# Mamba layers, ternary FFN, attention and experts in one kernel: two sums per tile instead of three, the decay to a chunk's end read from the exponentials, and calls in another order

### What is the reference?

```python
dt = jax.nn.softplus(dt + dt_bias)
A = -jnp.exp(A_log)
dA = jnp.exp(dt * A)

def step(state, inputs):
    dA_t, dt_t, x_t, B_t, C_t = inputs
    state = dA_t[:, :, None, None] * state + (dt_t[:, :, None] * x_t)[..., None] * B_t[:, None, None, :]
    y_t = jnp.einsum('bhpn,bn->bhp', state, C_t)
    return (state, y_t)
...
y = y + Dp * xh; y = y * jax.nn.silu(z)
y = y * jax.lax.rsqrt(jnp.mean(y * y, -1, keepdims=True) + EPS) * rms_w
return y @ out_w.T
```

### What was edited?

The sum with `low` per tile is gone (two sums, `decay` has two planes). `decayed` takes the decay to the chunk's end from the last column of `L`, so it waits for `L`, and `between` waits until `decayed` of two chunks earlier has read `L`. Some semaphores are split in two, with the same meaning. From the first chunk on, many calls of TensorE, VectorE, ScalarE and GpSimd stand in another order; the calls are the same, except for the number of `stay_warm`.

```diff
-        decay = ring("decay", 2, [P, 3, NC, NH])
+        decay = ring("decay", 2, [P, 2, NC, NH])
...
-        p_dt, p_sums = turns[0][:, 0:NC * NH], turns[0][:, 0:3 * NC * NH]
+        p_dt, p_sums = turns[0][:, 0:NC * NH], turns[0][:, 0:2 * NC * NH]
...
             def decayed(g):
 
-                n, c = divmod(g, NC)
                 at(pool, gt_free, g + 1)
-                if c == 0:
-                    pool.wait_ge(decay_ready, n + 1)
-                v.tensor_tensor(xdec[g % 2][:, :, :], xdt[g % 2][:, :, :], heads(decay[n % 2][:, 1, c, :]), ALU.mult)\
+                at(pool, L_ready, g + 1)
+                v.tensor_tensor(xdec[g % 2][:, :, :], xdt[g % 2][:, :, :], heads(L[g % 2][:, :, Q - 1]), ALU.mult)\
                     .then_inc(xdec_ready, 1)
...
-                    v.tensor_tensor(faded[:, :, :], state[:, :, :], heads(decay[n % 2][:, 2, c, :]), ALU.mult)\
+                    v.tensor_tensor(faded[:, :, :], state[:, :, :], heads(decay[n % 2][:, 1, c, :]), ALU.mult)\
                         .then_inc(faded_ready, 1)
...
# GpSimd's list, one stretch
-            masked(4)
-            decayed(4)
             decayed(5)
+            masked(5)
+            fade(5)
             decayed(6)
-            steps(7)
-            fade(5)
-            masked(5)
+            fade(6)
+            steps(8)
             masked(6)
...
-                for k, w in enumerate((tri, low, ones)):
+                for k, w in enumerate((tri, ones)):
                     last = mm(p_sums[:, k * NC * NH:(k + 1) * NC * NH], w, a[n % 2][:, :, :].rearrange("p c h -> p (c h)"),
                               start=True, stop=True)
...
# TensorE's list, two stretches
+            chunk_front(3)
+            sums(1)
             differences(3)
-            sums(1)
             project_out(0)
-            chunk_front(3)
             chunk_back(2)
             turn_y(1)
+            differences(4)
...
             att_start()
             stay_warm(turns[1])
+            stay_warm(turns[1])   (12 more such lines)
             att_out(0)
-            stay_warm(turns[1])   (7 such lines)
             att_out(1)
...
             def between(g):
                 at(act, diff_full, g + 1)
                 at(act, mt_ready, g - 1)
+                at(act, xdec_ready, g - 1)
                 f(L[g % 2][:, :, :], p_diff[:, :, :], ACT.Exp).then_inc(L_ready, 1)
...
# ScalarE's list, one stretch
             tables("gelu")
-            squares(12)
             gelu(0, 0)
             gelu(0, 1)
+            age_rows()
             gelu(0, 2)
             gelu(0, 3)
-            squares(13)
             tables("natural_log_exp")
+            squares(12)
             gated_rstd(12)
...
# VectorE's list, one stretch
-            gate_own(0)
+            past_values()
+            gate_own(0)
+            gate_own(1)
-            past_values()
             out_own(0)
-            scan_own(7)
-            gate_own(1)
+            out_own(1)
```

More of the change, by code:

```diff
@@ L241, in program @@
         (mixk_ready, mixv_ready, vt_full, vt_ready, keys_full, ew_raw, ew_ready, gathered, prod_step, am_ready, prev_step, prev_ready,
-         xo_step, own_mix_ready, k_full, r_full, kw_full, bv_ready, eu_ready, ev_ready, er_raw, clipped,
-         prods_ready, run_ready, ab_ready, gate_ready, inv_ready, oatt_ready, att_step,
+         xo_step, own_mix_ready, k_full, r_full, kw_full, bv_ready, eu_ready, ev_ready, er_raw, keep_set, clipped,
+         prods_ready, run_ready, ab_ready, gate_ready, lden_ready, inv_ready, oatt_ready, att_step,
          x3_ready) = sems("mixk mixv vt_f vt keys_f ew_raw ew gathered prod_st am prev_st prev xo own_mix k_f r_f kw_f bv eu ev "
-                                     "er_raw clipped prods run ab gate_o inv oatt att_st x3")
+                                     "er_raw keep clipped prods run ab gate_o lden inv oatt att_st x3")
         (x3T_full, x3T_ready, logits_full, ex_ready, chain, w_ready, rden_ready, ages_ready, g_full, g_read, u_full, u_read, c_full, c_read,
-         s4_ready, y4_ready) = sems(
-            "x3T_f x3T logits_f ex chain w rden ages g_f g_read u_f u_read c_f c_read s4 y4")
+         moe_step, s4_ready, y4_ready) = sems(
+            "x3T_f x3T logits_f ex chain w rden ages g_f g_read u_f u_read c_f c_read moe_st s4 y4")
         late = ((watt[:, :, :], "watt"), (wvn[:, :, :], "wvn"), (dk, "dk"), (dcol[:, :], "dcol"), (ages, "ages"),
@@ L427, in _ @@
             gated_wout(0)
+            carried_taps(0)
             gated_wout(1)
@@ L430, in _ @@
             decayed(0)
+            fade(1)
+            masked(1)
             decayed(1)
-            carried_taps(0)
-            masked(1)
+            decayed(2)
+            steps(4)
             masked(2)
-            fade(1)
+            steps(5)
             fade(2)
-            steps(4)
-            decayed(2)
+            masked(3)
             decayed(3)
-            masked(3)
             fade(3)
+            masked(4)
             fade(4)
-            steps(5)
+            decayed(4)
             steps(6)
-            masked(4)
-            decayed(4)
+            steps(7)
             decayed(5)
+            masked(5)
+            fade(5)
             decayed(6)
-            steps(7)
-            fade(5)
-            masked(5)
+            fade(6)
+            steps(8)
             masked(6)
-            steps(8)
-            fade(6)
             masked(7)
+            add_input(0)
             carried_taps(1)
             decayed(7)
-            add_input(0)
+            steps(9)
             fade(7)
-            steps(9)
             steps(10)
             masked(8)
+            steps(11)
             decayed(8)
+            masked(9)
+            fade(9)
             decayed(9)
-            steps(11)
-            fade(9)
-            masked(9)
             decayed(10)
+            masked(10)
             add_input(1)
-            masked(10)
             fade(10)
+            steps(12)
             masked(11)
+            decayed(11)
+            steps(13)
             fade(11)
-            decayed(11)
-            steps(12)
-            steps(13)
+            decayed(12)
             steps(14)
             masked(12)
+            steps(15)
             fade(12)
-            decayed(12)
-            steps(15)
             masked(13)
+            decayed(13)
             masked(14)
-            decayed(13)
+            decayed(14)
             fade(13)
@@ L859, in _ @@
             project_z(1, 1)
+            chunk_front(4)
+            turn_y(2)
             chunk_back(3)
-            turn_y(2)
-            chunk_front(4)
             project_out(2)
-            differences(4)
+            differences(5)
+            chunk_front(5)
+            chunk_back(4)
             turn_y(3)
-            chunk_front(5)
+            chunk_front(6)
             project_out(3)
-            differences(5)
-            chunk_front(6)
-            chunk_back(4)
+            differences(6)
@@ L871, in _ @@
+            turn_y(4)
+            chunk_back(5)
             turn_in(2)
-            differences(6)
+            project_out(4)
+            chunk_front(7)
             project_dt(2)
+            project_x(2, 0)
+            project_x(2, 2)
             project_x(2, 1)
[L875 to L878, removed]
             differences(7)
-            chunk_front(7)
             chunk_back(6)
+            turn_y(5)
             differences(8)
-            project_out(4)
@@ L884, in _ @@
             sums(2)
+            project_out(5)
             chunk_back(7)
-            turn_y(5)
+            mean_weight(1)
+            turn_y(6)
             project_z(2, 0)
-            project_out(5)
-            mean_weight(1)
             project_z(2, 1)
-            turn_y(6)
+            project_out(6)
             chunk_front(8)
-            project_out(6)
             differences(9)
+            turn_y(7)
             chunk_front(9)
-            turn_y(7)
+            project_out(7)
@@ L897, in _ @@
+            chunk_front(10)
+            differences(10)
             chunk_back(8)
-            chunk_front(10)
-            project_out(7)
-            differences(10)
+            turn_in(3)
+            chunk_back(9)
+            project_x(3, 1)
             turn_y(8)
-            chunk_back(9)
-            turn_in(3)
-            project_out(8)
[L905 to L909, removed]
+            project_x(3, 0)
@@ L910, in _ @@
+            project_dt(3)
+            chunk_front(11)
+            differences(11)
+            project_x(3, 2)
+            project_out(8)
             chunk_back(10)
+            project_z(3, 0)
             turn_y(9)
-            project_x(3, 2)
+            project_z(3, 1)
+            differences(12)
             project_out(9)
+            chunk_front(12)
+            turn_y(10)
             chunk_back(11)
-            project_z(3, 0)
-            turn_y(10)
-            project_z(3, 1)
+            sums(3)
@@ L925, in _ @@
             project_out(11)
```

(228 more changed lines are left out.)

102 lines of the change are left out of this document (44 added, 58 removed).

### What does the profiler show before the change?

One profiled execution on the slowest core, in us unless ns is written; L12 is line 12 of the kernel. 1 busy time (PEld: TensorE's weight loads), 2 busy tenths in 40 slices (PEclk: granted clock), 3 DMA queues, 4 the chain that ended last, 5 costly groups with the idle time before them and its releaser, 6 DMA issues.

```text
span 200.6 us, 3525 instructions; the slowest of 8 cores (198.0 to 200.6 us)
## 1 busy us (share of the span) xinstructions
PE 186.5 (93%) x1116; PEld 146.9 (73%) x1116; DVE 155.6 (78%) x445; ACT 128.7 (64%) x308; POOL 90.4 (45%) x124
## 2 busy tenths in 40 slices
PE   7799999999999999999899999999999899678990
PEld 3556868867678886776699765878777699577880
DVE  3478589868799679985888986537769989985983
ACT  2257987986659948888663556925468359924440
POOL 4045577465679647739489400870015323400000
PEclk9969999999999999999999999999999999999998
DMA  5799990000000000000000000000000000000000
GB/s 85 188 261 292 233 340 29 0 3 2 0 0 3 2 0 3 2 0 0 0 5 0 0 0 3 0 0 0 5 2 0 0 3 0 0 0 3 0 0 26
DMA packets 3704, 7.47 MB, mean 37 GB/s; under 512 B 1507, under 2 KB 1763, under 8 KB 3559
## 3 DMA queue, kind: packets, MB, share of 16 engines
q1 hardware_dynamic: 3687, 7.26, 13.4%
HBM read 7.12 MB, written 0.13 MB: 36 GB/s over the span
## 4 chain that ended last, share of the span: by engine, by line
PE 68%; DVE 15%; ACT 9%; DMA 3%; issue 3%; SPq 1%; DVEq 0%; ACTq 0%
PE p_y L608 5%; PE p_diff L576 5%; PE turn L553 5%; PE turn L731 4%; PE p_ds L613 3%; PE p_out L632 3%; DMA x<-in_x 3%; PE p_y L601 2%; ACT L1172 2%; PE turn L569 2%; PE turn L718 2%; PE p_gt L586 2%; PE p_ds L809 2%; DVE w L1802 2%; PE p_gt L676 2%
## 5 line engine op out<-in xcount | busy, mean ns | idle before, releaser
L1567 DVE SCALAR_TENSOR_TENSOR acc<-turn,par,acc 128x511 f32<-128x511 f32 (+2 forms) x36 | 26.2, 744 | 3.7 <-ACT acc L1125 3.3
L311 POOL TENSOR_TENSOR st<-a,cst 128x512 f32<-128x512 f32 x16 | 17.5, 1102 | 17.2 <-DVE a L1552 11.0
L336 POOL TENSOR_TENSOR mt<-gm,L 128x512 f32<-128x512 f32 x16 | 20.4, 1273 | 10.0 <-DVE gm L1575 6.0
L397 POOL TENSOR_TENSOR w<-run,w 128x512 f32<-128x512 f32 x8 | 10.6, 1327 | 30.0 <-DVE run L1796 30.0
L1172 ACT ACT_TABLE_LOAD x16 | 20.5, 1283 | 0.3
L576 PE MATMUL p_diff<-st,cst 128*128 128x512 f32 x32 | 16.6, 602 | 0.1
L608 PE MATMUL p_y<-xdt,mt 128*128 128x64 f32 x128 | 16.1, 268 | 0.0
L608 PEld LDWEIGHTS p_y<-xdt,mt 128*128 128x128 f32 x128 | 15.6, 192 | 0.0
L553 PE MATMUL turn<-u,win 128*128 128x512 f32 x24 | 13.7, 665 | 0.4 <-DVE raw L1540 0.4
L345 POOL TENSOR_TENSOR xdec<-xdt,decay 128x256 f32<-128x256 f32 x16 | 10.2, 642 | 6.8 <-DVE btok L1577 6.8
L1138 ACT ACTIVATE L<-p_diff 128x512 f32<-128x512 f32 x16 | 9.5, 591 | 4.1 <-PE p_diff L576 3.9
(11 more groups left out here) (291 smaller groups left out, 535.5 us busy)
## 6 DMA issues: line engine op xcount, KB each, us to landing
watt<-in_watt SPq DMA_DIRECT2D x1, 1536.0 KB
win<-in_win SPq DMA_DIRECT2D x2, 322.0 KB, 4.9
x<-in_x SPq DMA_DIRECT2D x2, 256.0 KB, 4.4
wvn<-in_wvn SPq DMA_DIRECT2D x1, 512.0 KB
wo<-in_wo SPq DMA_DIRECT2D x1, 512.0 KB
gproj<-in_gproj SPq DMA_DIRECT2D x1, 512.0 KB
uproj<-in_uproj SPq DMA_DIRECT2D x1, 512.0 KB
dproj<-in_dproj SPq DMA_DIRECT2D x1, 512.0 KB
```

Of the source, the lines that this page charges most:

```text
L311: v.tensor_tensor(st[g % 2][:, :, :], a[n % 2][:, c, :].unsqueeze(2).broadcast_to([P, NH, Q]), tri.unsqueeze(1).broadcast_to([P, NH, Q]), ...
L336: v.tensor_tensor(mt[g % 2][:, :, :], gm[g % 2][:, :].unsqueeze(1).broadcast_to([P, NH, Q]), L[g % 2][:, :, :], ALU.mult).then_inc(mt_read ...
L397: v.tensor_tensor(w4[f_][:, 2:, 1:], run[f_][:, :, 0:OWN], w4[f_][:, 2:, 1:], ALU.add).then_inc(ab_ready, 1)
L1567: v.scalar_tensor_tensor(acc[:, j, late:], turns[XBANK[i]][:, 0:TT - late], par[:, l, w:w + 1], acc[:, j, late:], ALU.mult, ALU.add).then_ ...
```

### How fast was the old version?

| what | value |
| --- | --- |
| time, median of 3 runs | 201.68 us (200.56 to 202.12) |
| the profiled execution | 202.43 us |
| its span on the slowest core (6) | 200.6 us (198.0 to 200.6 on the 8 cores) |
| PE busy | 186.5 us (93%) |
| DVE busy | 155.6 us (78%) |
| ACT busy | 128.7 us (64%) |
| POOL busy | 90.4 us (45%) |
| PE's share of the chain that ended last | 68% |

### Faster or slower?

Run time went down by 0.57%.

| | before | after |
| --- | --- | --- |
| time, median of 12 runs | 201.32 us | 200.1 us |
| ratio after to before | | 0.9943 (0.9921 to 0.9965) |
| the profiled execution | 202.43 us | 199.97 us |
| its span on the slowest core | 200.6 us (core 6) | 198.0 us (core 3) |
| spans of the 8 cores | 198.0 to 200.6 us | 195.7 to 198.0 us |

The account below looks back on a forecast made before the run. The prediction took TensorE as the limit in the Mamba stage and VectorE's gating and output products as the chain in the attention's end. 201.7 - 0.8 (sums) - about 0.5 (reordering) = 200.4 us, range 197.4 to 203.9 us.

Parts of the forecast that it names:

- the new order: Reordered calls, mainly in the Mamba stage: about 0.5 us gained, at best TensorE's small gaps of 1.3 us.
- Four sums fewer are worth 0.76 us: Mamba stage, TensorE: a third of each tile's sums removed saves 0.19 us a tile, 0.76 us for four tiles.
- The scaling of x can no longer run ahead, but most of the wait is hidden: Mamba stage, GpSimd: scaling stays 613 ns, tied to the exponentials; TensorE's masked-tile products hide most of a 0.61 us wait.
- strongest way to the other side: Mamba stage: TensorE waits 0.61 us for scaled x in about half of 16 chunks, 205.8 us; over 1% slower: 0.21.
- The reordering can at best take out TensorE's gaps, 1.3 us between 22 and 110 us: TensorE, 22 to 110 us: reordering can remove at most its small gaps, 1.3 us in all; about 0.5 us counted.
- In the attention's end VectorE's total does not change, so nothing is gained: Attention's end: the chain is VectorE's gating and output products, total unchanged; added warming products counted at nothing.

### Why the time was as predicted, and which steps of the prediction were wrong

The time forecast, 200.4 us, is close to the 200.1 us measured, but by luck. The forecast gain of 1.3 us was made of 0.8 us for the four sums and 0.5 us for the new order. Measured on cores whose clock stayed up, the sums are worth 0.3 us and the rest 2.1 us, and half of the 2.4 us was then lost to a fallen clock, which the forecast did not have. The small term was too large, the large one too small, and the missing one made up for the difference.

**What made the kernel faster, and what took half of it back.** Measured on cores whose clock did not fall, from the first product that sums the decays within a chunk to the last output, the change gains 2.4 us (182.9 to 180.5 us). The order of the calls behind the Mamba stage brings 2.0 us of it: with only that order put back, 182.5 us. The Mamba stage, two sums and new order together, brings the other 0.5 us (1.96 and 0.46 us before rounding). The kernel's time is that of its slowest core, though, and there only 1.2 us arrive (201.32 to 200.1 us). A mean clock of 0.992 or less, the mark of a fall within the work, stands on 26 of 96 cores of the changed kernel's runs, against 12 of 272 before, and such a core ended 1.7 us later (median spans 198.0 and 196.3 us); 11 of the 12 runs compared had at least one. In the profiled execution of the changed kernel the clock fell from 2.4 to 1.2 GHz for 3.4 us on three cores, each time behind sixteen products with one moving column. With these products made 128 columns wide and nothing else changed, none of 48 cores fell, the cores took 180.5 to 180.7 us, as the changed kernel's undisturbed ones did (180.5 to 180.6 us), and the kernel took 198.6 us, ratio 0.9881 (0.9861 to 0.9901) to the kernel before.

**"Four sums fewer are worth 0.76 us": too large.** The size was taken from a third of the 0.57 us that six passes took on the chain, times four. With the third sum alone put back into the changed kernel the undisturbed cores took 0.3 us more (180.8 against 180.5 us). The first tile's sum was free: the first product of a chunk started as early with it as without. A place on the chain of waits in one tile does not make all four count.

**"The scaling of x can no longer run ahead, but most of the wait is hidden": true only with the new order.** With everything but the new order the kernel took 211.84 us, ratio 1.0511 (1.0456 to 1.0565), 10 us slower than before. GpSimd's list had the scaling of chunk 6 ahead of the masking of chunk 5. It had been ready early from the table of decays; tied to the exponentials it stood 7.04 us, and TensorE waited 4.32 us for the masked tile behind it, after which its clock fell too. With each scaling set right behind its own masking the waits of TensorE for GpSimd were gone, and the kernel took 204.67 us, still 1.4 us more on undisturbed cores than before; there two VectorE operations, now begun while GpSimd worked, took 0.85 and 0.73 us longer. The prediction named a wait of TensorE for the scaling as its strongest way to the other side, but priced it at 0.61 us a chunk, the length of the scaling. What was paid is the time until the scaling's input came, and the masking behind it in GpSimd's list paid it too. The new order had first to pay for the change; only then came its own gain.

**"The reordering can at best take out TensorE's gaps, 1.3 us between 22 and 110 us": the bound held in the Mamba stage, but not for the reordering as a whole.** Two sums and new order together brought 0.5 us there. The other 2.0 us of the gain lay behind it, where the forecast expected nothing.

**"In the attention's end VectorE's total does not change, so nothing is gained": wrong.** The work is the same, its duration is not. VectorE was 155.3 to 155.6 us busy before and 153.6 to 153.8 us after, by core. A clip, which keeps the values of a tile between two bounds, of 128 x 512 elements took 1.48 us where the median of the eight is 0.41 us: it began 0.07 us after a GpSimd operation and ended 0.28 us after that one's end. In the new order it begins 0.16 us before that operation and takes 0.40 us. With the old order behind the Mamba stage and two of GpSimd's operations held back until two such clips were done, these took 0.43 instead of 1.48 and 0.42 instead of 1.07 us, two others that GpSimd now met took 0.6 and 0.2 us longer, and the undisturbed cores gained 0.9 us (182.5 to 181.6 us), as much as the clips together had become shorter (0.96 us). So 0.9 of the 2.0 us are shown to be such collisions. The rest was not isolated. From the old order behind the Mamba stage to the new one, VectorE's own clips take 1.10 us less in all, its clips of the weights 0.31 us and its gates 0.53 us; that adds up to 1.94 us and fits the whole 2.0 us, but beyond the 0.9 us it is argued, not shown. The Trainium skill, "GPSIMD Engine Reference", section "Specifications", says that GpSimd's SBUF interfaces are shared with VectorE and that they contend where VectorE's instruction is in a two-port mode or has two SBUF inputs; the trace agrees that the two engines slow each other, with 1.48 against 0.40 us; in which mode the clip ran no trace here shows.

**The step that was missing: the clock.** The profiled rows before showed a clock of 1.00 from 22 to 110 us, and I took that as given. On one core of the changed kernel it was 0.50 of full speed from about 107 to 110.5 us, right behind sixteen one-column products, and the next sixteen products took 3.41 instead of 1.95 us. The Trainium skill, "TensorE: Matmul & The Clock Gate", section "The HAM clock gate", says that a hardware monitor sets the clock to 1.2 or 2.4 GHz by how busy the array has recently been. The trace agrees with the two levels; by its busy times TensorE was busy all along (1.00 of each microsecond), so the busy share of the profile does not announce the fall. That it was not a matter of when or where the runs were made shows in the kernel with GpSimd's operations held back, measured in the same session as the widened products: 11 of its 72 cores had a low mean clock, and the one in its profile fell behind the same one-column products. So it is shown that these falls follow from the one-column products; their rate is only counted. Why they come more often in the changed kernel than before is open (behind these products 3 of 8 profiled cores against 0 of 8): what stands ahead of them differs little, and no row tells the two apart.

### What carries over to other kernels?

When an operation's input is changed to one that comes later, look at what stands behind it in its engine's list. It has to move behind the work that it must not hold up, or that work waits with it (here 7.04 us on GpSimd and 4.3 us on TensorE, and a kernel 10 us slower, for a saving of 0.3 us). Moving calls also moves which operations of two engines coincide: look for operations far above the median of their kind, and for what the other engine did when they began. Judge a change on several cores by those whose clock stayed up as well as by the slowest: here 2.4 us had been gained and 1.2 were to be seen. Where one-column products stand ahead of a fallen clock, widening them is a cheap trial: 16 of them took 1.84 us with one column and 1.95 us with 128.

### What did the runs show of the hardware that I had not expected?

- TensorE was busy by the profile (1.00) with products of one moving column, and yet the granted clock fell to 0.50 behind them. With 128 columns instead none of 48 cores had such a fall.
- A VectorE clip of 128 x 512 elements took 0.40 us alone and 1.48 us when it began 0.07 us after a GpSimd operation of 1.27 us; when it began 0.16 us ahead of it, it was not slowed. The order of the two starts made the difference of 1.1 us.
- The later such a clip began within GpSimd's operation, the less it lost: on core 0 of the kernel before, of the changed one and of the one with GpSimd's operations held back, clips that began 0.07, 0.49, 0.56, 0.94, 0.97 and 1.16 us after GpSimd's start took 1.48, 1.07, 1.00, 0.71, 0.63 and 0.50 us. Each of them ended 0.28 to 0.29 us after GpSimd's end, so they look held until then and not merely slowed.
- Scaling by an operand that takes every 128th element of a tile took GpSimd 624 ns, against 613 ns from the small table.
